# Spreading weight pairs and query normalisers evenly through the projections of a linear-attention layer

## What was changed

The slots of the projections of tiles 2 to 7 are numbered through (12 per tile with queries, 8 without), and pair k is put at slot 1 + 47k // 20 instead of at places from a table. Before, the tiles had 4, 5, 5, 3, 4, 3 pairs; after, 5, 5, 5, 4, 3, 2. ScalarE casts two quarters in the pair's slot and the other two, which alone wait for the buffer's last store, one slot later; GpSimd sums at lag 1, VectorE at lag 2, and the queue issues the next load at lag 1 and the store at lag 3. The normalisers of chunks 0 to 6 run two steps behind each value group of tiles 4 to 7. The normaliser of chunk 7 moves from behind the second output to four places behind the fourth to fifth, its transpose is issued later, and `ln_sums` are spread between the last queries. The first four stored queries are loaded at the start of tile 4 instead of in its middle.

```diff
-PAIR_AFTER = {2: (1, 4, 7, 10), 3: (1, 3, 6, 8, 10), 4: (1, 3, 6, 8, 10),
-              5: (1, 3, 6), 6: (0, 2, 4, 6), 7: (0, 2, 4)}
-NORM_IN = {4: (0, 1), 5: (2,), 6: (3, 4), 7: (5, 6)}
+PAIR_AT = tuple(1 + (47 * k) // 20 for k in range(24))
+NORM_IN = {4: (0, 1), 5: (2, 3), 6: (4, 5), 7: (6,)}
-def pair_at(t, n):
-    if n not in PAIR_AFTER.get(t, ()):
-        return None
-    return sum(len(PAIR_AFTER[u]) for u in range(2, t)) + PAIR_AFTER[t].index(n)
+def pair_at(t, n, lag=0):
+    at = 12 * (min(t, TPS + 1) - 2) + 8 * max(t - TPS - 1, 0) + n - lag
+    return PAIR_AT.index(at) if at in PAIR_AT else None
 # sync_program
-                for g in {5: (0, 1), 6: (2,), 7: (3,)}.get(t, ()):
+                if t == TPS:
+                    for g in range(CPT):
+                        load_q(g)
+                for g in {5: (0, 1), 6: (2, 3)}.get(t, ()):
                     transpose_q(g)
                     load_q(g + CPT)
-                for n in range(12):
-                    k = pair_at(t, n)
-                    if k is not None:
-                        if k + 2 < NBLK:
-                            load_pair(k + 2)
-                        store_pair(k)
+                for n in range(12 if t <= TPS else 8):
+                    k = pair_at(t, n, 1)
+                    if k is not None and k + 2 < NBLK:
+                        load_pair(k + 2)
+                    if pair_at(t, n, 3) is not None:
+                        store_pair(pair_at(t, n, 3))
...
-                    if t == TPS and n == 6:
-                        for g in range(CPT):
-                            load_q(g)
...
-                if c < CPT:
+                if c < CPT - 1:
                     transpose_q(CPT + c)
                 if c + 2 < CPS:
                     load_x(c + 2)
+                if c == CPT:
+                    transpose_q(CPS - 1)
                 send_ln1(c)
 # vector_program, tiles 2 to 7
                 for c in range(CPT):
                     k_fin(t, c)
-                    if pair_at(t, c - 1) is not None:
-                        pair_sums(pair_at(t, c - 1))
+                    pair_sums(pair_at(t, c, 2))
...
+                for c in range(CPT):
+                    for g, step in norms[2 * c:2 * c + 2]:
+                        normalise(g, step)
+                    pair_sums(pair_at(t, CPT + c, 2))
...
                     cast_xt(t + 3, 0)
                     cast_xt(t + 3, 1)
-                    for g, step in norms:
-                        normalise(g, step)
 # vector_program, first outputs
             out_norm(0, 1)
-            for step in range(NORM_STEPS):
-                normalise(CPS - 1, step)
             out_sum(0, 2)
...
             out_sum(0, 3)
+            normalise(CPS - 1, 0)
             q_fin(5, 3)
             out_norm(0, 3)
             out_sum(0, 4)
+            normalise(CPS - 1, 1)
             q_fin(6, 0)
             out_norm(0, 4)
+            normalise(CPS - 1, 2)
+            normalise(CPS - 1, 3)
...
             out_sum(0, 6)
+            ln_sums(0, 0)
             q_fin(6, 2)
             out_norm(0, 6)
             out_sum(0, 7)
+            ln_sums(0, 1)
             q_fin(6, 3)
             out_norm(0, 7)
-            ln_sums(0, 0)
+            ln_sums(0, 2)
             q_fin(7, 0)
-            ln_sums(0, 1)
             q_fin(7, 1)
-            ln_sums(0, 2)
+            ln_sums(0, 3)
             q_fin(7, 2)
-            ln_sums(0, 3)
             q_fin(7, 3)
 # scalar_program
-            def pair_casts(k):
-                a11, a22, a12, a21 = w_quarters(k)
-                e.wait_ge(*pair_there(k, 0))
-                e.wait_ge(*pair_there(k, 1))
-                if k >= 2:
-                    e.wait_ge(d_wbf[k % 2], 16 * (k // 2))
-                elif k == 0:
-                    e.wait_ge(*w_cast(22))
-                e.activation(a11, quarter(k, 0, 0), AF.Copy)
-                e.activation(a22, quarter(k, 1, 1), AF.Copy)
-                e.activation(a21, quarter(k, 1, 0), AF.Copy)
-                e.activation(a12, quarter(k, 0, 1), AF.Copy).then_inc(act_pair, 1)
+            def pair_casts(t, n):
+                k = pair_at(t, n, 1)
+                if k is not None:
+                    a11, a22, a12, a21 = w_quarters(k)
+                    if k >= 2:
+                        e.wait_ge(d_wbf[k % 2], 16 * (k // 2))
+                    elif k == 0:
+                        e.wait_ge(*w_cast(22))
+                    e.activation(a11, quarter(k, 0, 0), AF.Copy)
+                    e.activation(a22, quarter(k, 1, 1), AF.Copy).then_inc(act_pair, 1)
+                k = pair_at(t, n)
+                if k is not None:
+                    a11, a22, a12, a21 = w_quarters(k)
+                    e.wait_ge(*pair_there(k, 0))
+                    e.wait_ge(*pair_there(k, 1))
+                    if k >= 2:
+                        e.wait_ge(pool_pair, k - 1)
+                        e.wait_ge(dve_pair, k - 1)
+                    e.activation(a21, quarter(k, 1, 0), AF.Copy)
+                    e.activation(a12, quarter(k, 0, 1), AF.Copy)
 # gpsimd_program
-                    if pair_at(t, c) is not None:
-                        pair_sums(pair_at(t, c))
-                for n in range(CPT, 3 * CPT):
-                    if pair_at(t, n) is not None:
-                        pair_sums(pair_at(t, n))
+                    pair_sums(pair_at(t, c, 1))
+                for n in range(CPT, 3 * CPT if t <= TPS else 2 * CPT):
+                    pair_sums(pair_at(t, n, 1))
```

More of the change, by code:

```diff
@@ L963, in pair_sums @@
             def pair_sums(k):
+                if k is None:
+                    return
                 a11, a22, a12, a21 = w_quarters(k)
@@ L1167, in vector_program @@
                 norms = [(g, step) for g in NORM_IN.get(t, ()) for step in range(NORM_STEPS)]
[L1168 to L1172, removed]
-                            normalise(g, step)
[L1174 to L1177, removed]
+                for c in range(CPT):
+                    for g, step in norms[2 * c:2 * c + 2]:
+                        normalise(g, step)
+                    pair_sums(pair_at(t, CPT + c, 2))
+                if t <= TPS:
                     for c in range(CPT):
@@ L1181, in vector_program @@
                             kvt_fin(0)
-                        if pair_at(t, 2 * CPT + c - 1) is not None:
-                            pair_sums(pair_at(t, 2 * CPT + c - 1))
+                        pair_sums(pair_at(t, 2 * CPT + c, 2))
                     cast_xt(t + 3, 0)
                     cast_xt(t + 3, 1)
-                    for g, step in norms:
-                        normalise(g, step)
             out_sum(0, 0)
@@ L1394, in scalar_program @@
                         store_q(t - 1, 3)
-                    if pair_at(t, c) is not None:
-                        pair_casts(pair_at(t, c))
+                    pair_casts(t, c)
                 for c in range(CPT):
@@ L1400, in scalar_program @@
                         a_fin(0, CPT * (t - TPS) + c)
-                    if pair_at(t, CPT + c) is not None:
-                        pair_casts(pair_at(t, CPT + c))
+                    pair_casts(t, CPT + c)
                 if t <= TPS:
@@ L1407, in scalar_program @@
                             s_fin(0)
-                        if pair_at(t, 2 * CPT + c) is not None:
-                            pair_casts(pair_at(t, 2 * CPT + c))
+                        pair_casts(t, 2 * CPT + c)
             q_exp(5, 0)
```

## The computation

```
q, k = elu(x @ Wq.T) + 1, elu(x @ Wk.T) + 1          # x: [16, 2048, 1024]
v = x @ Wv.T
KV  = einsum('bshd,bshe->bhde', k, v)
out = einsum('bshd,bhde->bshe', q, KV)
z   = einsum('bshd,bhd->bsh', q, k.sum(axis=1))
x = layernorm(x + (out / (z + 1e-6)) @ Wo.T)
h = silu(x @ (w_gate/127).T) * (x @ (w_up/127).T)     # 1024 -> 3072, int32 weights
x = layernorm(x + h @ (w_down/127).T)
```

## Where the time went without the edit

| what | value |
|---|---|
| time, median of 3 runs (lowest) | 1432.34 us (1429.05) |
| profiled execution: its own time / span of its slowest core | 1429.91 / 1428.4 us |
| spans of the 8 cores | 1420.2 to 1428.4 us |
| TensorE (PE) busy | 1382.8 us, 97% |
| VectorE (DVE), ScalarE (ACT), GpSimd (POOL) busy | 73%, 33%, 40% |
| stretch 109 to 421.4 us (312.4 us): PE, DVE busy | 292.98, 236.92 us |
| the same stretch: DMA share, rate | 0.82, 246 GB/s |
| granted TensorE clock, 200 to 220 us and 260 to 280 us | 0.78 and 0.91 |
| DVE busy, 260 to 280 us and 320 to 340 us | 19.44 and 18.62 of 20 us |

### One profiled run, no edit

The page is one execution under the profiler, slowest core; times in us unless marked ns, Lnnn a source line. Parts: engine busy times, 40 slices in busy tenths (PEclk is TensorE's granted clock), DMA queues, the critical chain, the costliest instruction groups (busy, mean ns, idle before and its releaser), DMA issues.

```text
span 1428.4 us, 21302 instructions; the slowest of 8 cores (1420.2 to 1428.4 us)
## 1 busy us (share of the span) xinstructions
PE 1382.8 (97%) x6434; PEld 629.3 (44%) x6564; DVE 1046.6 (73%) x1402; ACT 477.8 (33%) x725; POOL 567.6 (40%) x442
## 2 busy tenths in 40 slices
PE   6999989899999999999999999999999999999998
PEld 2444434344444444444444444444444444444443
DVE  2746755989778989766789886768988675777533
ACT  4424545453325554000454500035551002454200
POOL 2715644566017777100555520035553002444200
PEclk9999999999999999999999999999999999999999
DMA  9977798875996875683474447445453842444111
GB/s 288 316 246 237 223 288 248 267 259 169 227 299 198 288 241 185 219 211 105 162 243 153 140 163 182 153 141 170 174 169 130 192 133 101 175 153 155 47 68 67
DMA packets 133648, 270.89 MB, mean 190 GB/s; under 512 B 74912, under 2 KB 74912, under 8 KB 133408
## 3 DMA queue, kind: packets, MB, share of 16 engines
q1 hardware_dynamic: 128928, 261.13, 58.4%
q10 hardware_dynamic: 4608, 8.39, 1.8%
HBM read 195.04 MB, written 57.67 MB: 177 GB/s over the span
## 4 chain that ended last, share of the span: by engine, by line
PE 86%; DVE 5%; DMA 3%; issue 3%; POOL 1%; ACT 1%; SPq 0%; DVEq 0%; POOLq 0%; ACTq 0%
PE ps L703 39%; PE ps L737 22%; PE ps L628 14%; PE ps L694 7%; DMA w_stage<-wk 1%; DMA scr_gu<-wbf_a 1%; PE ps L757 1%; PE ps L791 1%; DVE texp L901 1%; PE ps L655 1%; PE ps L748 1%; DVE prod L942 1%; DVE z_f L949 0%; ACT texp L1269 0%; DMA ln1T<-ln_bf 0%
## 5 line engine op out<-in xcount | busy, mean ns | idle before, releaser
L703 PE MATMUL ps<-ln1T,ring_a 128*128 128x512 bf16 x992 | 239.0, 379 | 1.7
L1333 ACT ACTIVATE snap_g<-ps 128x512 f32<-128x512 f32 x144 | 85.8, 597 | 410.4 <-PE ps L703 410.4
L1505 POOL TENSOR_TENSOR stats<-stats,consts 128x1 f32<-128x1 f32 x64 | 35.4, 553 | 439.0 <-DVE stats L977 429.9
L703 PE MATMUL ps<-ln_sum,ring_a 128*128 128x512 bf16 x762 | 186.3, 379 | 4.1 <-DVE ln1T L1023 1.9
L737 PE MATMUL ps<-wd_sb,h_a 128*128 128x512 bf16 x731 | 164.8, 379 | 0.7
L737 PE MATMUL ps<-wd_sb,h_b 128*128 128x512 bf16 x727 | 164.6, 379 | 0.9
L703 PEld LDWEIGHTS ps<-ln1T,ring_a 128*128 128x128 bf16 x1024 | 99.9, 98 | 121.3 <-issue 1.4
L703 PE MATMUL ps<-ln1T,ring_b 128*128 128x512 bf16 x512 | 121.0, 379 | 0.0
L703 PEld LDWEIGHTS ps<-ln_sum,ring_a 128*128 128x128 bf16 x768 | 73.6, 97 | 98.6 <-issue 13.7
L1496 POOL TENSOR_TENSOR snap_g<-snap_g 128x512 f32<-128x512 f32 x48 | 60.8, 1267 | 140.2 <-ACT snap_g L1333 140.2
L1333 ACT ACTIVATE snap_u<-ps 128x512 f32<-128x512 f32 x144 | 83.7, 597 | 96.5 <-PE ps L703 51.2
(11 more groups left out here) (113 smaller groups left out, 2126.1 us busy)
## 6 DMA issues: line engine op xcount, KB each, us to landing
ring_a<-scr_gu SPq DMA_DIRECT2D x64, 896.0 KB, 5.5
ring_b<-scr_gu SPq DMA_DIRECT2D x32, 896.0 KB, 5.3
x_f<-x SPq DMA_DIRECT2D x32, 512.0 KB, 4.9
out<-outb SPq DMA_DIRECT2D x31, 512.0 KB, 2.9
wst<-wgi SPq DMA_DIRECT2D x24, 512.0 KB, 7.1
wst_w<-wdi SPq DMA_DIRECT2D x24, 512.0 KB, 6.3
scr_gu<-wbf_a SPq DMA_DIRECT2D x12, 896.0 KB, 5.5
scr_gu<-wbf_b SPq DMA_DIRECT2D x12, 896.0 KB, 6.6
```

Of the source, the lines that this page charges most:

```text
L703: mm = e.matmul(out, ring(n)[:, W_PART[i], j * 128:(j + 1) * 128], ln_operand(i, j), start=(j == 0 and not add), stop=(j == 3), skip_group ...
L1333: e.activation(snaps(b)[:, i, :], bank, AF.Copy).then_inc(act_snap, 1)
L1505: e.tensor_tensor(st[:, 15:16], st[:, 14:15], consts[:, 1:2], ALU.pow).then_inc(pool_rstd, 1)
```

## Timing with the edit

New time over old: 1.0074, so slower.

| | before | after |
|---|---|---|
| median time | 1430.56 us (8 runs) | 1439.7 us (8 runs) |
| ratio of the two, 95% interval | | 1.0074 [1.0053, 1.0096] |
| profiled execution: own time / span of the slowest core | 1429.91 / 1428.4 us | 1438.64 / 1437.1 us |
| first feed-forward block starts (median of the 8 cores) | 416.5 us | 421.5 us |
| ScalarE's waits for weight stores, 100 to 350 us, on the 8 cores | 11.1 to 24.9 us | 60.3 to 74.6 us |

The change makes the kernel slower by 0.74%, some 9 to 11 us. (One of each eight runs was slow, with the cores of a die at a lower clock, and is left out of the ratio, though not of the median.) The loss lies in the projections: on the two slowest cores the first block starts at 428.74 us against 421.44, 7.3 us of the 8.7 us by which their spans differ; on the median of the cores it starts 5.0 us later, of 5.8 us in the spans.

The account below looks back on a forecast made before the run. TensorE was taken to bound the kernel from 109 to 421 us; 11.0 us of waits and slow matmuls plus 3 us of the early stall gave 1432 - 14 = 1418 us, range 1408 to 1433.

Parts of the forecast that it names:

- the ceiling: TensorE's waits for VectorE in the projections, 16.8 us, plus slow matmuls after two of them: together 21.0 us, 1.5%.
- the 32 slowed ones: Matmuls at a lowered clock after a wait: 32 took 9.96 us, where 16 otherwise take 3.62; 2.9 us more.
- The 6.0 us wait behind two normalisers: TensorE's wait behind two whole normalisers that VectorE did in a burst; cut into steps, 6.0 us counted as won.
- 1.3 us of slow matmuls after it: 16 matmuls at a lowered clock took 4.89 us instead of 3.62; 1.3 us counted as won.
- The 1.8 us at the outputs: TensorE's wait for the first output sums; won as the last query chunk's normaliser leaves the stretch before the third.
- the 1.9 us ahead of the first block: TensorE's wait for the last sums ahead of the first block; won by moving block sums ahead of the last queries.
- The sum of these, 11.0 us: Gain claimed from the waits of 6.0, 1.8 and 1.9 us and 1.3 us of slow matmuls.
- the early stall: 3.6 us wait plus 2.9 us slow matmuls, behind a weight store landing in 16.91 us; half, 3 us, counted won.
- The strongest way to the other side: Stores again take 17 us; ScalarE stalls three more times, 6.5 us each, ahead of exponentials: 1438 us; no separate chance given.

## Looking back

### Why the prediction was wrong

Main cause: the change made the kernel slower, 1439.7 us against 1430.56, because it put most pairs' stores behind the load at the next pair's place in the queue's list. That load waits for ScalarE's casts of the next pair, and those wait for the store of the pair before, so the stores of the two buffers went one after the other and ScalarE stood still in front of the exponentials and of the copies of values that TensorE needs. With the store alone put one slot earlier, ahead of that load, the kernel took 1421.26 us instead of 1437.85, 16.6 us less (both with transposing transfers made plain copies, by which the change itself moves from 1439.7 to 1437.85 and the kernel before from 1430.56 to 1430.24). ScalarE's waits for stores fell from 61.5 to 73.3 us a core to 11.3 to 22.0.

- **What bounds the stretch, and the ceiling.** The prediction said that TensorE bounds the projections and that only its waits and the matmuls at a lowered clock can be won, 21.0 us in all. This held: the best variant, the one with the store ahead, took 9.0 us less than the kernel before (both with copies). (By the 3.62 us that the prediction names for 16 matmuls, the 32 slowed ones lost 2.7 us, not 2.9.)
- **The 6.0 us wait behind two normalisers, and 1.3 us of slow matmuls after it.** Counted as won by cutting the normalisers into steps. The burst is gone, but a wait of 3.5 to 4.6 us for keys came on every core two groups later, where there was none of note. With only the normalisers, the query loads and the end of the stretch changed, and slots and pairs handled as before, it was 3.9 us on the slowest core, so some 2 of the 6.0 us were won there.
- **The 1.8 us at the outputs and the 1.9 us ahead of the first block.** Counted as won by moving the last normaliser and the block sums. Both waits are gone, though a new wait of 0.8 us within the first block takes part of the second.
- **The sum of these, 11.0 us, was too large.** With only this part of the change the kernel gained 4.9 us (interval 0.4 to 9.3). Besides that wait for keys, on the slowest core of that run one of 5.1 us for values stood in place of the won ones, behind a weight store: a wait that is removed is worth only what the next one does not take.
- **The step that failed** is the one on the early stall, 3.6 us of waiting behind a weight store and 2.9 us of slow matmuls: "Splitting ScalarE's casts postpones the wait for it, but the store is also issued later; I count half, 3 us." It weighed two delays against each other and missed that they are linked. A store that stands behind a load waiting on casts that wait on the other buffer's store is not just later, it is serial. With slots two apart, as between 15 of the 23 neighbouring pairs, both fall to the same step of the list, load first. The early wait itself stayed, 3.47 us on the slowest core after, though the matmuls behind it are not slow there. In place of the 3 us won, the new slots and handling of the pairs cost some 12 us, an estimate from the ratios to the kernel before with all of the change (1.0052) and with the old slots and handling (0.9966). The place of the store outweighs that loss: 16.6 us were won back by moving it alone. Whether the even slots and the split casts win anything of themselves is open: with the store ahead the ratio is 0.9943, and its interval overlaps with that of the old slots and handling.
- **The strongest way to the other side** had ScalarE stall three more times ahead of the exponentials, behind stores of 17 us, and gave 1438 us. It named the right place; that it came within 1.7 us of the measured 1439.7 is luck, for its reason was half right. From 100 to 350 us on the slowest core after, no store took more than 12.8 us, and ScalarE had 16 such waits there, against 6 before. The median store did take longer than before, 8.9 us against 5.9, but with the store ahead it was 9.5 in the fastest kernel of all; they were issued too late. The trace of before could have told it: from 100 to 350 us the list stood 103.4 us in 22 waits for GpSimd's sums, at the store, and the change moved the load of the next pair ahead of that place.
- **The matmuls after the waits.** TensorE's granted clock, which is 1.00 (2.4 GHz) in undisturbed stretches, has a mean of 0.83 from 220 to 240 us on the slowest core after, where a part runs at the lower level (1.2 GHz) behind a 5.2 us wait; 0.78 from 200 to 220 us before, behind a 3.6 us wait. One group of matmuls took 5.30 us after a wait of 2.7 us, against 3.62 otherwise. So some of the new waits cost more than their own length, as the forecast had it for the old ones.

### What to carry to other kernels

The list of transfers here stopped at its first unmet wait: a block complete at 129.1 us was stored at 134.3 because a load ahead of it had to wait. Before an operation is moved to a later slot, write down for each entry what it waits for, and look for a chain through the other buffer: a store that stands behind a load which waits for work that the other buffer's store holds up makes the two buffers work like one. When an engine in the middle begins to wait for a store, look first at when the store was ready and when it was issued; only if the two agree is it a matter of how fast it lands.

### What the runs showed that was not expected

Making all 64 transposing transfers plain copies of the same bytes in 256-byte pieces did not change the time of the kernel before (1.0006 [0.9991, 1.0021]). Stores with the same landing time (median 9.4 and 9.5 us) gave kernels 16.6 us apart, by the place of the store in the list. And cutting a burst of two normalisers into steps did not simply remove the 6.0 us wait behind it: 3.5 to 4.6 us of waiting for keys stood two groups later on every core.
